# Two expert stages written out as straight code, with one expert-number load per tile on PE

## The chip, the cores and the metric

One core of a Trainium2 chip runs the whole program. The metric is device time in microseconds (us), the median of three runs. Engines: PE (TensorE; PEld is its weight load), DVE (VectorE), ACT (ScalarE), POOL (GpSimd) and SP (SyncE).
## What is computed

Two layers, each an attention block and a mixture-of-experts block with a residual. The expert blocks are what the change touches. `x` has 8 x 256 = 2048 rows of 128. There are 8 experts, each token goes to two of them.

```python
x = x + _L0_xattn_ref(_layernorm(x), ctx, ...)
x = x + _L0_ffn_ref(_layernorm(x), gate_w, w1, w2, w3)
x = x + _L1_xattn_ref(_layernorm(x), ctx, ...)
x = x + _L1_ffn_ref(_layernorm(x), gate_kernel, w0, w1, wo)
...
mult1, mult2, idx = _sparse_mixer_top2(scores, JITTER_EPS)
for e in range(E):
    w_tok = mult1 * (idx[:, 0] == e) + mult2 * (idx[:, 1] == e)
    h = jax.nn.silu(x @ w1[e].T) * (x @ w3[e].T)
    out = out + w_tok[:, None] * (h @ w2[e].T)
```

The second layer's expert block has the same shape (128 to 512 twice, silu times gate, 512 to 128), with top-2 weights from a softmax.

## The kernel before, in words

The program alternates two kinds of stage, with a barrier of all engines between them (`next_phase`, L1567): attention of layer 0, experts of layer 0, attention of layer 1, experts of layer 1. During an attention stage the rows of the tokens are scattered into `rows_in` in HBM, sorted by expert. Each expert stage then runs over SLOTS = 39 tiles of 128 rows (32 full ones and up to 7 more, since a tile holds rows of one expert only). Which expert a tile belongs to is only known at run time: DVE writes the table `expert_of` (39 numbers) and the table `block_of` (where the tile's rows lie). Weights of all eight experts are in SBUF (`w_exp`).

What each engine does for tile t:

- SP (`ffn_sync`, L1268): reads `block_of[t]` into a register and loads the rows into one of four buffers `s_rows` (L1289, L1290). The buffer is free when tile t-4 is transposed and its destinations (`dest_step`) are computed.
- PE (`ffn_tensor`, L1365): transposes the rows (L1381, one matmul); multiplies them by the expert's up and gate weights (L1391, 4 passes of 512 columns, as float32 takes two passes); transposes the hidden tile `s_hid` (L1402, 4); multiplies by the expert's down weights (L1413, 8 passes).
- ACT (`ffn_scalar`, L1334): copies the transposed rows (L1344), copies the transposed hidden tile to `s_hidT` (L1350), applies silu (L1356).
- DVE (`ffn_vector`, L1524): copies the down result to `s_out` (L1537), multiplies silu by gate into `s_hid` (L1542), and computes where each row's result goes (L1549 to L1559).
- POOL (`ffn_gpsimd`, L1314): scatters `s_out` to `results` in HBM (L1327).

The order on PE is written out by hand and software-pipelined. One slot of PE's program is: rows of tile t+1 (L1381), up and gate of tile t (L1391), hidden transposes of tile t-1 (L1402), down of tile t-2 (L1413). DVE's order in a slot is: copy of the down result of t-2, then the hidden tile of t, then its destinations. So the hidden tile of t waits for the down matmuls that stand in the same slot.

It stands twice in a slot: ahead of up and gate (L1385, for tile t) and ahead of down (L1408, for tile t-2). Each matmul that uses the register has a register instruction ahead of it for the address.

All five engines run the stage through the same helper, `run_blocks` (L157). A block is four tiles. Blocks -1 and 0 are straight code, blocks 1 to 8 one hardware loop (`Fori`, L162, 8 iterations, body executed once per four tiles), blocks 9 and 10 straight code. In the loop the number of the tile and the semaphore thresholds are affine in the loop's register, so that some waits compare with a register that an instruction computes first. Outside it they are constants.

Of the kernel before, what the change touches and what calls it, by code (L numbers as in the profile page):

```python
# [22 lines left out]
P = 128  # L23
B, NQ, NK, D = 8, 256, 512, 128
# [5 lines left out]
E, F = 8, 512  # L30
# [93 lines left out]
class Block:  # L124
# [6 lines left out]
    def at(self, f):  # L131

        if self.it is None:
            return f(self.j)
        j = self.layer.loops
        return f(j) + (f(j + 1) - f(j)) * self.it

    def live(self, f, n):
        return self.it is not None or 0 <= f(self.j) < n
# [17 lines left out]
def run_blocks(eng, layer, emit):  # L157

    for j in range(-1, layer.loops):
        emit(Block(layer, j=j))  # L160
    if layer.pairs - 1 - layer.loops > 1:
        with eng.Fori(0, layer.pairs - 1 - layer.loops) as it:  # L162
            emit(Block(layer, it=it))
    else:
        emit(Block(layer, j=layer.loops))
    for j in range(layer.pairs - 1, layer.pairs + layer.tail):
        emit(Block(layer, j=j))

def build(nc, a, out):  # L170

    L = [Layer(0), Layer(1)]
    with ExitStack() as ctx:
# [1078 lines left out]
        class Tiles:  # L1252

            pairs = -(-SLOTS // 4)
            loops = 1
            tail = 1
# [11 lines left out]
        def ffn_sync(sp, n):  # L1268
# [22 lines left out]
            run_blocks(sp, Tiles, emit)  # L1291
# [22 lines left out]
        def ffn_gpsimd(pool, n):  # L1314
# [15 lines left out]
            run_blocks(pool, Tiles, emit)  # L1330
# [3 lines left out]
        def ffn_scalar(act, n):  # L1334
# [22 lines left out]
            run_blocks(act, Tiles, emit)  # L1357
# [7 lines left out]
        def ffn_tensor(pe, n):  # L1365
            z = Z[n]
            pe.wait_ge(w_exp_in, 16 * W_EXP_DMAS[n])

            pe.wait_ge(z["placed"], 2)

            def emit(blk):
                at, live, some = blk.at, blk.live, blk.some
                for q in range(4):

                    t = lambda j: 4 * j + q + 1
                    if live(t, SLOTS):
                        cyc = lambda j: t(j) // 4 + 1
                        pe.wait_ge(z["rows_in"][(q + 1) % 4], at(lambda j: 16 * cyc(j)))
                        if some(t, 1):
                            pe.wait_ge(z["rows_taken"], at(t))  # L1380
                        nc.tensor.transpose(rowsT_ps, s_rows[:, (q + 1) % 4, 0:D], ident[:]).then_inc(z["rows_t"], 1)  # L1381

                    t0 = lambda j: 4 * j + q
                    if live(t0, SLOTS):
                        e = pe.value_load(expert_of[0:1, bass.ds(at(t0), 1)], min_val=0, max_val=E - 1)  # L1385
                        pe.wait_ge(z["rows_taken"], at(lambda j: t0(j) + 1))
                        if some(t0, 2):
                            pe.wait_ge(z["act_done"], at(lambda j: t0(j) - 1))
                            pe.wait_ge(z["hid_done"], at(lambda j: t0(j) - 1))
                        for k, dst in ((0, up_ps[q % 2]), (1, gate_ps[q % 2])):  # L1390
                            ins = nc.tensor.matmul(dst, s_rowsT[:, q % 2, :],  # L1391
                                                   w_exp[:, k, bass.ds(e, 1), :].rearrange("p e f -> p (e f)"),
                                                   start=True, stop=True)
                        ins.then_inc(z["up_done"], 1)

                    t1 = lambda j: 4 * j + q - 1
                    if live(t1, SLOTS):
                        pe.wait_ge(z["hid_done"], at(lambda j: t1(j) + 1))
                        if some(t1, 1):
                            pe.wait_ge(z["hidT_taken"], at(t1))  # L1400
                        for c in range(FC):
                            ins = nc.tensor.transpose(hidT_ps[:, c * P:(c + 1) * P],  # L1402
                                                      s_hid[:, (q + 1) % 2, c * P:(c + 1) * P], ident[:])
                        ins.then_inc(z["hid_t"], 1)

                    t2 = lambda j: 4 * j + q - 2
                    if live(t2, SLOTS):
                        e = pe.value_load(expert_of[0:1, bass.ds(at(t2), 1)], min_val=0, max_val=E - 1)  # L1408
                        pe.wait_ge(z["hidT_taken"], at(lambda j: t2(j) + 1))
                        if some(t2, 2):  # L1410
                            pe.wait_ge(z["out_taken"], at(lambda j: t2(j) - 1))
                        for c in range(FC):
                            ins = nc.tensor.matmul(down_ps[q % 2], s_hidT[:, q % 2, c * P:(c + 1) * P],  # L1413
                                                   w_exp[:, 2, bass.ds(e, 1), c * P:(c + 1) * P
                                                         ].rearrange("p e f -> p (e f)"),
                                                   start=(c == 0), stop=(c == FC - 1))
                        ins.then_inc(z["down_done"], 1)
            run_blocks(pe, Tiles, emit)

# [103 lines left out]
        def ffn_vector(dve, n):  # L1524
# [36 lines left out]
            run_blocks(dve, Tiles, emit)  # L1561
# [93 lines left out]
```

## Time and profile before

| | us |
|---|---|
| median of 3 runs | 1193.82 |
| runs | 1193.38 to 1193.97 |
| span of the profiled execution, first to last instruction | 1191.8 |
| PE busy in it | 1024.8 (86%) |
| DVE busy | 786.2 (66%) |
| ACT busy | 616.9 (52%) |
| POOL busy | 433.8 (36%) |

The profile is one execution, taken by the hardware profiler; its own time is its span, 1191.8, and what lies between the span and the run's measured time is outside the instructions. Matmuls are pipelined and their ends are modelled, so starts tell more than durations: two matmuls that start 0.43 us apart keep the array busy, even where each is given as 0.59 long. A row of the timeline merges neighbours of one kind ("x4"). The bracket at its end is idle time of that engine just before, and the releaser that the profiler's semaphore events point to. "issue" means that nothing it waited for is visible. Register loads, semaphore waits and branches belong to the sequencer and are not counted as busy time of the engine.

### The profile page before, as it was taken

To read this page: it belongs to the slowest core of one execution; us is meant where nothing else is said; L and a number is where in the kernel's file an instruction comes from. 1 tells how busy PE (TensorE), PEld (TensorE's weight loads), DVE (VectorE), ACT (ScalarE), POOL (GpSimd) and SP (SyncE) were. 2 spreads that over 40 slices of the span, in tenths; PEclk is the share of its full clock that TensorE was granted. 3 is DMA by queue.
4 is the path that set the end of the run, shared out by engine and by line. 5 is a ranking of instruction groups with operands and counts; after the bars stand their busy time and mean duration, and the time that the engine had idled before them with its cause. 6 is when DMAs were issued, how large, how long until landed. Compare 5 with 4: busy or idle time off the path is not lost.

```text
span 1191.8 us, 26260 instructions
## 1 busy us (share of the span) xinstructions
PE 1024.8 (86%) x7545; PEld 537.8 (45%) x7546; DVE 786.2 (66%) x2056; ACT 616.9 (52%) x897; POOL 433.8 (36%) x769
## 2 busy tenths in 40 slices
PE   3799999999999999974999945999999995399993
PEld 1244444444444444452666622444444543166662
DVE  4878878888888888535443437778888865444434
ACT  1177776767676766761333321577666673133331
POOL 5253544343434342331222222334355434122221
PEclk9799999999999999996999975899999997699997
DMA  3365452323333333110111133334444400111114
GB/s 88 60 170 130 97 134 49 89 48 86 49 85 49 85 49 77 52 46 23 41 36 38 36 91 58 57 55 82 88 103 95 95 12 21 28 37 38 38 39 117
DMA packets 82664, 79.53 MB, mean 67 GB/s; under 512 B 10553, under 2 KB 74561, under 8 KB 82593
## 3 DMA queue, kind: packets, MB, share of 16 engines
q1 hardware_dynamic: 71184, 45.48, 19.9%
q0 software_dynamic: 11408, 33.15, 9.6%
q8 instruction: 38, 0.62, 0.2%
q14 instruction: 34, 0.27, 0.1%
HBM read 28.09 MB, written 21.60 MB: 42 GB/s over the span
## 4 chain that ended last, share of the span: by engine, by line
PE 70%; DVE 10%; issue 6%; ACT 3%; DMA 3%; POOL 3%; SPq 2%; POOLq 1%; DVEq 0%; ACTq 0%
PE ps L755 15%; PE ps L724 15%; PE ps L738 13%; PE ps L1391 12%; DVE row_max L943 4%; PE ps L1413 4%; PE ps L1402 3%; PE ps L648 2%; ACT s_act L1356 2%; DMA stack<-max_rows 1%; DVE xn L1008 1%; POOLq L1569 1%; PE ps L657 1%; PE ps L654 1%; SPq L1298 1%
## 5 line engine op out<-in xcount | busy, mean ns | idle before, releaser
L943 DVE TENSOR_REDUCE row_max<-ps 128x1 f32<-128x512 f32 x768 | 501.2, 684 | 125.1 <-PE ps L738 120.6
L780 ACT ACTIVATE probs<-ps 128x1024 f32<-128x1024 f32 x384 | 393.1, 1024 | 184.3 <-PE ps L724 182.7
L738 PE MATMUL ps<-stack 96*128 96x512 bf16 x768 | 258.9, 403 | 43.4 <-DVE row_max L943 26.4
L755 PE MATMUL ps<-probs,vpad 128*32 128x256 f32 x3072 | 249.1, 393 | 0.4 <-ACT outT L773 0.3
L724 PE MATMUL ps<-stack 128*128 128x256 bf16 x1536 | 238.1, 278 | 3.4 <-DMA stack<-max_rows 3.4
L724 PEld LDWEIGHTS ps<-stack 128*128 128x128 bf16 x1536 | 120.5, 98 | 173.1 <-issue 119.8
L1391 PE MATMUL ps<-w_exp,s_rowsT 128*128 x312 | 156.5, 625 | 15.2 <-ACT s_rowsT L1344 10.5
L1327 POOL DMA_INDIRECT results<-s_out,s_place x78 | 74.7, 957 | 231.1 <-DVE s_dest L1549 135.7
L738 PEld LDWEIGHTS ps<-stack 96*128 96x128 bf16 x768 | 75.8, 99 | 130.4 <-DVE row_max L943 102.2
L1350 ACT COPY s_hidT<-ps 128x512 f32<-128x512 f32 x78 | 45.6, 585 | 171.0 <-PE ps L1402 171.0
L1537 DVE COPY s_out<-ps 128x128 f32<-128x128 f32 x78 | 22.7, 291 | 137.7 <-PE ps L1413 137.7
L755 PEld LDWEIGHTS ps<-probs,vpad 128*32 128x32 f32 x3072 | 63.7, 108 | 96.1 <-issue 68.5
L1413 PE MATMUL ps<-w_exp,s_hidT 128*128 x624 | 83.8, 278 | 0.9 <-issue 0.5
L1391 PEld LDWEIGHTS ps<-w_exp,s_rowsT 128*128 128x128 f32 x312 | 54.9, 196 | 65.5 <-issue 65.3
L1230 POOL DMA_INDIRECT rows_in<-t_rows,t_pos x64 | 63.7, 996 | 47.2 <-DVE t_pos L920 31.4
L1413 PEld LDWEIGHTS ps<-w_exp,s_hidT 128*128 128x128 f32 x624 | 75.8, 192 | 2.7 <-issue 2.2
L1542 DVE TENSOR_TENSOR s_hid<-ps,s_act 128x512 f32<-128x512 f32 x78 | 53.4, 685 | 9.1 <-ACT s_act L1356 9.1
L1402 PEld LDWEIGHTS ps<-ident,s_hid 128*128 128x128 f32 x312 | 38.7, 141 | 43.3 <-issue 31.9
L1133 POOL CAST max_parts<-row_max 128x16 bf16<-128x16 f32 x48 | 9.4, 197 | 127.9 <-DVE row_max L943 127.9
L1356 ACT ACTIVATE s_act<-ps 128x512 f32<-128x512 f32 x78 | 47.1, 603 | 5.2 <-PE ps L1391 5.2
L1402 PE MATMUL ps<-ident,s_hid 128*128 128x128 f32 x312 | 47.0, 273 | 2.2 <-DVE s_hid L1542 2.0
L1381 PE MATMUL ps<-ident,s_rows 128*128 128x128 f32 x78 | 22.3, 286 | 30.7 <-DMA s_rows<-rows_in 30.7
(200 smaller groups left out, 1009.4 us busy)
## 6 DMA issues: line engine op xcount, KB each, us to landing
stack<-parts SPq DMA_DIRECT2D x192, 64.0 KB
rows_in<-zero_rows POOLq DMA_DIRECT2D x21, 520.0 KB, 5.4
w_exp<-in_L_ffn_w_dram POOLq DMA_DIRECT2D x40, 256.0 KB, 4.6
stack<-parts SPq DMA_DIRECT2D x96, 96.0 KB
stack<-parts SPq DMA_DIRECT2D x192, 32.0 KB
s_rows<-rows_in SPq DMA_DIRECT2D x78, 65.0 KB, 1.8
ctx_sb<-in_ctx_dram SPq DMA_DIRECT2D x16, 256.0 KB, 3.1
w_exp<-results SPq DMA_DIRECT2D x32, 128.0 KB, 2.8
```

Source lines behind the costliest of these rows:

```text
L724: ins = nc.tensor.matmul(score[s % 2][:, i, :], stack[:, slot, 4 * pp + i, kt * P:(kt + 1) * P], stack[:, slot, 4 * pp + i, NK:KQ], start= ...
L738: nc.tensor.matmul(maxs[t], stack[0:MROW, slot, s % 8, NK + t * P:NK + (t + 1) * P], stack[0:MROW, slot, s % 8, 0:NK], start=True, stop=Tr ...
L755: ins = nc.tensor.matmul(oacc[32 * i:32 * i + 32, f, :], vpad[:, f, pp, kt, i, :], probs[:, sp_ % 4, i, :], start=(sp_ % UNIT == 0), stop= ...
L780: nc.scalar.activation(probs[:, s % 4], score[s % 2], ACT.Exp, scale=SCALE).then_inc(z["exp_done"], 1)
L943: nc.vector.tensor_reduce(row_max[:, c2, t, s % 8:s % 8 + 1], maxs[t], axis=AX.X, op=ALU.max, negate=True).then_inc(z["mx_taken"], 1)
L1230: nc.gpsimd.indirect_dma_start(out=rows_in, out_offset=bass.IndirectOffsetOnAxis(ap=t_pos[:, k, t:t + 1], axis=0), in_=t_rows[:, par, t, : ...
L1327: nc.gpsimd.indirect_dma_start(out=results, out_offset=bass.IndirectOffsetOnAxis(ap=s_place[:, i:i + 1], axis=0), in_=s_out[:, q % 2, :], ...
L1356: nc.scalar.activation(s_act[:, q % 2, :], up_ps[q % 2], ACT.Silu).then_inc(z["act_done"], 1)
L1391: ins = nc.tensor.matmul(dst, s_rowsT[:, q % 2, :], w_exp[:, k, bass.ds(e, 1), :].rearrange("p e f -> p (e f)"), start=True, stop=True)
L1402: ins = nc.tensor.transpose(hidT_ps[:, c * P:(c + 1) * P], s_hid[:, (q + 1) % 2, c * P:(c + 1) * P], ident[:])
L1413: ins = nc.tensor.matmul(down_ps[q % 2], s_hidT[:, q % 2, c * P:(c + 1) * P], w_exp[:, 2, bass.ds(e, 1), c * P:(c + 1) * P].rearrange("p e ...
L1542: nc.vector.tensor_tensor(s_hid[:, q % 2, :], gate_ps[q % 2], s_act[:, q % 2, :], ALU.mult).then_inc(z["hid_done"], 1)
```

## The change

The expert stages no longer go through `run_blocks`. A helper emits all blocks of a stage as straight code for SP, ACT, DVE and POOL, so that every tile number and every wait is a constant. PE's code is rewritten as one Python loop over the slots. The order of its matmuls and its waits are the same; the expert's number of tile t+1 is loaded behind the up and gate matmuls of tile t, kept in a register until the down matmuls of that tile, and so loaded once per tile. The attention stages keep their loops.

```diff
-        class Tiles:
-
-            pairs = -(-SLOTS // 4)
-            loops = 1
-            tail = 1
+        def run_tiles(emit):
+
+            for j in range(-1, -(-SLOTS // 4) + 1):
+                emit(Block(None, j=j))
...
-            run_blocks(sp, Tiles, emit)
+            run_tiles(emit)
...
-                    if live(t0, SLOTS):
-                        e = pe.value_load(expert_of[0:1, bass.ds(at(t0), 1)], min_val=0, max_val=E - 1)
-                        pe.wait_ge(z["rows_taken"], at(lambda j: t0(j) + 1))
...
-                    if live(t2, SLOTS):
-                        e = pe.value_load(expert_of[0:1, bass.ds(at(t2), 1)], min_val=0, max_val=E - 1)
-                        pe.wait_ge(z["hidT_taken"], at(lambda j: t2(j) + 1))
...
+            def expert(t):
+
+                return bass.ds(pe.value_load(expert_of[0:1, t:t + 1], min_val=0, max_val=E - 1), 1)
+
+            ids = {}
+            for t in range(-1, SLOTS + 2):
+                if t + 1 < SLOTS:
+                    pe.wait_ge(z["rows_in"][(t + 1) % 4], 16 * ((t + 1) // 4 + 1))
...
+                    nc.tensor.transpose(rowsT_ps, s_rows[:, (t + 1) % 4, 0:D], ident[:]).then_inc(z["rows_t"], 1)
+
+                if 0 <= t < SLOTS:
+                    pe.wait_ge(z["rows_taken"], t + 1)
...
+                    for k, dst in ((0, up_ps[t % 2]), (1, gate_ps[t % 2])):
+                        ins = nc.tensor.matmul(dst, s_rowsT[:, t % 2, :],
+                                               w_exp[:, k, ids[t], :].rearrange("p e f -> p (e f)"), start=True, stop=True)
+                    ins.then_inc(z["up_done"], 1)
+                if t + 1 < SLOTS:
+                    ids[t + 1] = expert(t + 1)
+
+                if 0 <= t - 1 < SLOTS:
+                    pe.wait_ge(z["hid_done"], t)
...
+                if 0 <= t - 2 < SLOTS:
+                    pe.wait_ge(z["hidT_taken"], t - 1)
...
+                        ins = nc.tensor.matmul(down_ps[t % 2], s_hidT[:, t % 2, c * P:(c + 1) * P],
+                                               w_exp[:, 2, ids[t - 2], c * P:(c + 1) * P].rearrange("p e f -> p (e f)"),
+                                               start=(c == 0), stop=(c == FC - 1))
```

The same replacement of `run_blocks(..., Tiles, emit)` stands in `ffn_gpsimd`, `ffn_scalar` and `ffn_vector`.

Two places of PE's program show the move. First a slot in the loop of the program before, from the hidden transposes on (`f_hid_done0` is the semaphore by which DVE says that the hidden tile is ready, L1385 and L1408 are the two loads, "ISA" are register instructions; the further address and matmul rows of down are left out):

```order
L1402 MATMUL ps<-ident,s_hid 128x128 [waits f_hidT_taken0,f_hid_done0]
L1402 MATMUL ps<-ident,s_hid 128x128 x3
L1408 TENSOR_LOAD expert_of
L1408 ISA x2
L1413 ISA [waits f_out_taken0,f_hidT_taken0]
...
L1380 REGISTER_ALU [waits f_rows_in0_0]
L1381 MATMUL ps<-ident,s_rows 128x128 [waits f_rows_taken0]
L1385 ISA
L1385 TENSOR_LOAD expert_of
L1385 ISA x2
L1391 ISA [waits f_hid_done0,f_act_done0,f_rows_taken0]
L1391 MATMUL ps<-w_exp,s_rowsT 128x512
```

And one slot of the changed program, from the rows' transpose on (L1372 is the load):

```order
L1380 MATMUL ps<-ident,s_rows 128x128 [waits f_rows_taken0,f_rows_in0_1]
L1388 ISA [waits f_hid_done0,f_act_done0,f_rows_taken0]
L1388 MATMUL ps<-w_exp,s_rowsT 128x512
L1388 ISA
L1388 MATMUL ps<-w_exp,s_rowsT 128x512
L1372 TENSOR_LOAD expert_of
L1372 ISA x2
L1399 MATMUL ps<-ident,s_hid 128x128 [waits f_hidT_taken0,f_hid_done0]
L1399 MATMUL ps<-ident,s_hid 128x128 x3
L1408 ISA [waits f_out_taken0,f_hidT_taken0]
L1408 MATMUL ps<-w_exp,s_hidT 128x128
```

Both loads stood between the wait on the hidden tile and the next up and gate matmuls; the one that is left stands behind up and gate and ahead of that wait. The register additions for the thresholds (L1380, L1385) are gone.

The second place is the end of a stage, where no rows and no up and gate matmuls are left. PE before, from the last tile's hidden transposes on:

```order
L1402 MATMUL ps<-ident,s_hid 128x128 [waits f_hidT_taken0,f_hid_done0]
L1402 MATMUL ps<-ident,s_hid 128x128 x3
L1408 TENSOR_LOAD expert_of
L1408 ISA x2
L1413 ISA [waits f_out_taken0,f_hidT_taken0]
L1413 MATMUL ps<-w_exp,s_hidT 128x128
```

And PE in the changed program at the same point:

```order
L1399 MATMUL ps<-ident,s_hid 128x128 [waits f_hidT_taken0,f_hid_done0]
L1399 MATMUL ps<-ident,s_hid 128x128 x3
L1408 ISA [waits f_out_taken0,f_hidT_taken0]
L1408 MATMUL ps<-w_exp,s_hidT 128x128
L1408 ISA
```

Here the load between the last hidden transposes and the down matmuls is gone; the number is in a register by then.

## Rows read from the trace of the kernel before

**Rows 1.** Page, part 4: the chain that ended last, by engine.

```profile
PE 70%; DVE 10%; issue 6%; ACT 3%; DMA 3%; POOL 3%; SPq 2%; POOLq 1%; DVEq 0%; ACTq 0%
```

**Rows 2.** Window over the first expert stage: us, busy and (count) of PE, PEld, DVE, ACT, POOL; clock.

```profile
552.00:694.00 142.00, 132.79 (x658) 85.59 (x658) 59.57 (x245) 52.94 (x119) 35.41 (x37) 0.98 0.13 35
```

**Rows 3.** Timeline, PE, loop stretch: start us, us, line, tiles, count [idle before <-releaser].

```profile
598.88 0.27 PE L1381 MATMUL ps<-ident,s_rows 128*128 128x128 f32 x1
598.99 1.88 PE L1391 MATMUL ps<-w_exp,s_rowsT 128*128 x4
600.71 0.60 PE L1402 MATMUL ps<-ident,s_hid 128*128 128x128 f32 x4
601.14 1.14 PE L1413 MATMUL ps<-w_exp,s_hidT 128*128 x8
...
602.63 1.98 PE L1391 MATMUL ps<-w_exp,s_rowsT 128*128 x4 [0.25 <-ACT s_act L1356]
...
605.89 1.90 PE L1391 MATMUL ps<-w_exp,s_rowsT 128*128 x4
...
608.06 1.06 PE L1413 MATMUL ps<-w_exp,s_hidT 128*128 x8
608.95 0.27 PE L1381 MATMUL ps<-ident,s_rows 128*128 128x128 f32 x1
609.95 1.98 PE L1391 MATMUL ps<-w_exp,s_rowsT 128*128 x4 [0.72 <-ACT s_rowsT L1344]
```

**Rows 4.** Timelines of DVE and ACT in the same stretch.

```profile
599.38 0.69 DVE L1542 TENSOR_TENSOR s_hid<-ps,s_act 128x512 f32<-128x512 f32 x1
...
600.74 0.16 DVE L1559 TENSOR_TENSOR s_place<-s_dest,row_spare 128x1 uint32<-128x1 f32 x1
...
602.52 0.68 DVE L1542 TENSOR_TENSOR s_hid<-ps,s_act 128x512 f32<-128x512 f32 x1
...
601.83 0.60 ACT L1356 ACTIVATE s_act<-ps 128x512 f32<-128x512 f32 x1
```

**Rows 5.** PE's sequencer by line, 598.9 to 602.6 us: ns min/median/max, first to last start us.

```profile
L1408 PEldq TENSOR_LOAD <-expert_of x1: 303/303/303, 600.2 to 600.2; - x1
...
L1411 PEldq EVENT_SEMAPHORE  x1: 51/51/51, 600.9 to 600.9; - x1
...
L1385 PEldq TENSOR_LOAD <-expert_of x1: 313/313/313, 601.7 to 601.7; - x1
...
L1389 PEldq EVENT_SEMAPHORE  x1: 51/51/51, 602.4 to 602.4; - x1
```

**Rows 6.** Timeline, PE: first tiles and end of both expert stages.

```profile
561.74 0.66 PE L1402 MATMUL ps<-ident,s_hid 128*128 128x128 f32 x4
...
563.89 1.98 PE L1391 MATMUL ps<-w_exp,s_rowsT 128*128 x4
...
577.49 1.97 PE L1391 MATMUL ps<-w_exp,s_rowsT 128*128 x4
...
687.00 1.98 PE L1391 MATMUL ps<-w_exp,s_rowsT 128*128 x4
...
691.31 0.66 PE L1402 MATMUL ps<-ident,s_hid 128*128 128x128 f32 x4 [1.01 <-DVE s_hid L1542]
692.22 2.41 PE L1413 MATMUL ps<-w_exp,s_hidT 128*128 x16 [0.25 <-issue]
...
1042.56 1.98 PE L1391 MATMUL ps<-w_exp,s_rowsT 128*128 x4 [0.26 <-issue]
...
1165.46 1.98 PE L1391 MATMUL ps<-w_exp,s_rowsT 128*128 x4
```

**Rows 7.** SP's row loads, line 1290: timeline from 598 us, and the line's landing times.

```profile
601.81 35.60 SPq L1290 DMA_DIRECT2D s_rows<-rows_in  x11
...
DMA to landing us min/median/max: 1.7/1.8/1.9
```

**Rows 8.** Page, part 3, an instruction queue: packets, MB, share of 16 engines' span.

```profile
q8 instruction: 38, 0.62, 0.2%
```

More of the change, by code:

```diff
@@ L1329, in emit @@
                             in_=s_out[:, q % 2, :], in_offset=None).then_inc(z["rows_out"][q % 2], 16)
-            run_blocks(pool, Tiles, emit)
+            run_tiles(emit)
             for q in range(2):
@@ L1356, in emit @@
                         nc.scalar.activation(s_act[:, q % 2, :], up_ps[q % 2], ACT.Silu).then_inc(z["act_done"], 1)
-            run_blocks(act, Tiles, emit)
+            run_tiles(emit)
             act.wait_ge(z["route_step"], EXP_AT[n])
@@ L1369, in ffn_tensor @@
             pe.wait_ge(z["placed"], 2)
[L1371 to L1383, printed above, removed]
-                    if live(t0, SLOTS):
-                        e = pe.value_load(expert_of[0:1, bass.ds(at(t0), 1)], min_val=0, max_val=E - 1)
-                        pe.wait_ge(z["rows_taken"], at(lambda j: t0(j) + 1))
[L1387 to L1406, printed above, removed]
-                    if live(t2, SLOTS):
-                        e = pe.value_load(expert_of[0:1, bass.ds(at(t2), 1)], min_val=0, max_val=E - 1)
-                        pe.wait_ge(z["hidT_taken"], at(lambda j: t2(j) + 1))
[L1410 to L1417, printed above, removed]
@@ L1418, in ffn_tensor @@
-            run_blocks(pe, Tiles, emit)
+            def expert(t):
[4 more added lines that the diff above has]
+                    pe.wait_ge(z["rows_in"][(t + 1) % 4], 16 * ((t + 1) // 4 + 1))
+                    if t >= 0:
+                        pe.wait_ge(z["rows_taken"], t + 1)
+                    nc.tensor.transpose(rowsT_ps, s_rows[:, (t + 1) % 4, 0:D], ident[:]).then_inc(z["rows_t"], 1)
+                if 0 <= t < SLOTS:
+                    pe.wait_ge(z["rows_taken"], t + 1)
+                    if t >= 2:
+                        pe.wait_ge(z["act_done"], t - 1)
+                        pe.wait_ge(z["hid_done"], t - 1)
+                    for k, dst in ((0, up_ps[t % 2]), (1, gate_ps[t % 2])):
[6 more added lines that the diff above has]
+                    pe.wait_ge(z["hid_done"], t)
+                    if t >= 2:
+                        pe.wait_ge(z["hidT_taken"], t - 1)
+                    for c in range(FC):
+                        ins = nc.tensor.transpose(hidT_ps[:, c * P:(c + 1) * P],
+                                                  s_hid[:, (t - 1) % 2, c * P:(c + 1) * P], ident[:])
+                    ins.then_inc(z["hid_t"], 1)
+                if 0 <= t - 2 < SLOTS:
+                    pe.wait_ge(z["hidT_taken"], t - 1)
+                    if t >= 4:
+                        pe.wait_ge(z["out_taken"], t - 3)
+                    for c in range(FC):
+                        ins = nc.tensor.matmul(down_ps[t % 2], s_hidT[:, t % 2, c * P:(c + 1) * P],
+                                               w_exp[:, 2, ids[t - 2], c * P:(c + 1) * P].rearrange("p e f -> p (e f)"),
+                                               start=(c == 0), stop=(c == FC - 1))
+                    ins.then_inc(z["down_done"], 1)
+                    del ids[t - 2]
@@ L1560, in emit @@
                                                 ).then_inc(z["dest_step"], 1)
-            run_blocks(dve, Tiles, emit)
+            run_tiles(emit)
             route(dve, n, 2)
```

## The prediction

> **What bounds the kernel now.** I read the chain that ended last first, to see which engine the time goes to: 70% of it is PE and 6% is "issue", time in which an engine waited for nothing the profile shows [rows 1]. The change touches the two expert stages alone, so next came a window over the first of them: PE has work recorded for 132.79 of 142.00 us, at a granted clock of 0.98, while DVE, ACT and POOL are busy 59.57, 52.94 and 35.41 us [rows 2]. PE is the engine to read, and the question is whether its array or its instruction supply sets the pace.
>
> The timeline answers that. Call U the up and gate matmuls of tile t, H the transposes of hid(t-1), D the down matmuls of t-2 and T the transpose of the rows of t+1. In the loop, U starts at 598.99, 602.63, 605.89, 609.95 [rows 3]: steps of 3.64, 3.26 and 4.06, and on average some 3.55 a tile. The array needs less. Where nothing interrupts it, T to U is 0.11, U to H 1.72, H to D 0.43 and D to T 0.89 (the 608.06 and 608.95 rows) [rows 3]: 3.15, or 3.17 with the roundings the other way. I take 3.16 us as the **array's floor** for one tile.
>
> What fills the difference is PE's sequencer. It issues in order and stops at H until hid is ready. hid of the slot that starts at 598.99 waits for the D of that slot (601.14 + 1.14 = 602.28), is computed from 602.52 and ends at 603.20 [rows 3, 4]. The hid before it ended at 599.38 + 0.69 = 600.07, and the next U started at 602.63: 2.56 us. In those 2.56 us the sequencer shows two expert-number loads. The one at 600.2 comes right behind the wait on hid, and the wait of D that follows it stands at 600.9. The second is at 601.7 with the next wait at 602.4 [rows 5]. Each block (the load of 0.30 or 0.31, the bounds check and assert behind it, the address step ahead of it) takes 0.8 us; 2.56 - 1.6 leaves about 1.0 us for the waits and addresses of H, D, T and U.
>
> So there is a **two-tile loop**: U start, D end (+3.29), hid end (+0.92), sequencer (+2.6), U two tiles later. That is 6.8 to 6.9 us, against 2 x 3.16 = 6.32 on the array, and 598.99 to 605.89 is 6.90. The pair of tiles in which the loop branches is worse: 602.63 to 609.95 is 7.32 [rows 3], so the branch and its register arithmetic add 0.42. This is why every second U is late and the one between starts on time. The names that the idle column gives ("<-ACT s_act", "<-ACT s_rowsT") are the last semaphores seen, and not the cause: s_act ended at 602.43 and belongs to a later tile [rows 4].
>
> **The change, part by part.** *The loop goes.* 0.42 us for every four tiles, 8 iterations, 2 stages: 6.7 us at most, counted in the sum below. POOL, SP, ACT and DVE lose their branches and threshold arithmetic too; none of them is what PE waits for here, so I cost that at nothing. SP's cover: after s_place ends at 600.90 SP issues the row load at 601.81, landing 1.8 us later at 603.6 [rows 4, 7], 3.5 us after hid ended at 600.07. The rows are wanted at the T that closes two more slots, 2 x 3.16 - 1.08 - 0.11 = 5.1 us after hid. 1.6 us are left, and if they were used up each further tenth would cost 0.1 us a tile, 7 us in all.
>
> *The load moves and is halved.* Behind U's issue the sequencer does load, check and assert for tile t+1 (0.8 us), then stops at H for hid, as it does now. From hid to the issue of U only about 1.0 us is left, so U is queued at hid + 1.0, and the array wants it 3.16 - 1.08 = 2.08 after hid: U is no longer late. Load included, the sequencer is done 1.8 us after hid, and the next hid comes 3.16 after the last. The cover is 1.3 us; with no cover at all the block would cost 0.8 x 78 = 62 us, with none of it moved nothing changes.
>
> *Who is late next.* hid ends 1.08 us after U starts (600.07 against 598.99) [rows 3, 4], and H is wanted 1.72 after U starts, its weight load one matmul earlier, at 1.29. Margin 0.2. That slot is one where the array ran without a gap, so the measured margin is the one to expect. ACT is nearly as close: s_act ends at 602.43, 0.09 before hid starts [rows 4].
>
> *Straight code has to be fetched.* The trace has tiles whose code runs for the first time: those from 563.89 to 577.49 take 13.60 / 4 = 3.40 us [rows 6], below the loop's 3.55, so I price fetching at nothing, with the bound under the rivals. [...]
>
> *Sum.* First stage, tile 3 to tile 38: 687.00 - 563.89 = 123.11 us now, 35 x 3.16 = 110.6 then: -12.5. Second stage, 1165.46 - 1042.56 = 122.90 [rows 6]: -12.3. Tile 3 itself: H at 561.74, U at 563.89, 2.15 later; without the load D follows H at once and U comes about 0.5 + 0.89 + 0.11 = 1.5 later: -0.65, the same in both stages. End of a stage: D of tile 37 starts 0.91 after the last H, of which 0.4 is the load, and the two last D take 2.41 where 16 passes at 0.111 and one tail make 2.06 [rows 6]; the last D also waits for ACT's copy, so I take -0.7, not -0.75. The first three tiles run at half clock and are bound by the array: nothing. In all 24.8 + 1.3 + 1.4 = **27.5 us**. The profiled span of 1191.8 would become 1164.3; the median of 1193.82 lies 2.0 above that span, and I let this offset stand: **1166.3 us**.
>
> **The rivals.**
> *Another chain binds just above the floor.* The margin of 0.2 at H, or ACT's 0.09, is too thin, and H waits a little on every tile. For: all margins are measured on slots that follow a late one, never on two early ones in a row. Against: nothing in the slot of 598.99 stalled. A tile of 3.25 to 3.30 gives 70 x 0.09 to 70 x 0.14, 6 to 10 us back: 1172 to 1176.
> *The load does not get out of the way.* Say the sequencer cannot run so far ahead of the array, and the load still stands before the next U. Then only the loop goes: 3.45 a tile, half of the 6.90 above, so 35 x 3.45 = 120.75 and -2.4 and -2.15 in the two stages: about 1189. Against: at present the sequencer reads the number at 600.2, while the matmuls of U (from 598.99, 1.88 long) are still running [rows 3, 5].
> *Slower: the fetch of straight code.* PE now executes 11 different tiles' code in a stage and repeats 4 of them; after the change 39, so 28 more a stage, 56 in all. If each cost more than 27.5 / 56 = 0.49 us in stalls, the kernel would be slower than before; at 0.8 us it would stand near 1211. A packet of the one instruction queue takes 0.2% of 16 engines' 1191.8 us, over 38: 1.0 us [rows 8], so it would need one exposed packet for every two tiles, on PE or on an engine PE waits for. For: the other four engines also get straight code. Against: the 3.40 us of the first-run tiles [rows 6]. Partly exposed, it lands in the same place as the first rival.
>
> **Chances.** The array's floor (1163 to 1169) 0.72; another chain, or fetches partly exposed (1169 to 1177) 0.17; only the loop goes (1180 to 1190) 0.05; fetches that eat the gain 0.02, and more than the gain 0.04. About 0.2%, 2.4 us, can be told from no change. So faster 0.94, within 0.2% 0.02, slower 0.04. The range reaches from 1163.0 (3.15 a tile, the larger gains at both ends, and a little from the engines I priced at nothing) to 1174.0, well into the first rival.
>
> **What would show it.** Right: in the changed profile U follows U by 3.15 to 3.20 us on every tile, with no alternation; the sequencer's loads stand during U, half as many as now; D follows the last H by about 0.5. The idle time ahead of U's weight loads goes from a step on every second tile to none. Wrong: steps above 3.25 with PE waiting at H on hid (first rival), an alternation that stays (second), gaps at PE with every semaphore already set, at even distances in code (third).

## The result, and the profile after

| | before | after |
|---|---|---|
| median of 4 runs, us | 1193.89 | 1165.05 |
| runs, us | 1193.38 to 1194.1 | 1164.04 to 1165.48 |
| profiled execution: span, us | 1191.8 | 1162.4 |
| PE busy in it, us | 1024.8 | 1008.2 |

The ratio of the times is 0.976, with a 95% interval of 0.9746 to 0.9774: 2.4% faster, 28.8 us. The forecast was 1166.3 in 1163.0 to 1174.0. The profiled execution took 1164.04 us.

The page of the changed kernel, first the two instruction queues of its part 3 (packets, MB, share of 16 engines' span), then the chain of part 4:

```profile
q8 instruction: 48, 0.79, 0.3%
q14 instruction: 43, 0.35, 0.1%
...
PE 73%; DVE 11%; issue 4%; DMA 3%; POOL 3%; ACT 2%; SPq 2%; POOLq 1%; DVEq 0%; ACTq 0%
```

"issue" fell from 6% to 4% of the whole span and PE rose from 70% to 73% [rows 1]. The same chain inside the windows over the first expert stage, before (552 to 694 us) and after (552 to 679 us), shows the change more plainly:

```profile
by line: PE ps L1391 52.1%; PE ps L1413 14.6%; PE ps L1402 12.5%; issue 8.3%; ACT s_act L1356 7.0%; PE ps L1381 2.0%; ACT s_rowsT L1344 1.5%; DVE s_hid L1542 1.0%; ACTq L162 0.7%; ACT s_hidT L1350 0.3%; ACTq L1341 0.2%; ACTq L1343 0.1%
```

```profile
by line: PE ps L1388 52.6%; PE ps L1408 26.8%; PE ps L1399 13.8%; PE ps L1380 3.5%; DMA s_rows<-rows_in 1.5%; DVE s_hid L1536 1.1%; ACT s_act L1355 1.0%; issue 0.9%; DVE s_out L1531 0.2%; ACT s_hidT L1349 0.0%
```

There "issue" fell from 8.3% to 0.9%, and PE's matmuls are 97% of what is left. The price is 10 more instruction packets on the first queue, 48 against 38 [rows 8], and 9 more on the second, 43 against 34.

The window over the first expert stage of the changed kernel (us, busy and count of PE, PEld, DVE, ACT, POOL; clock, DMA share, GB/s):

```profile
552.00:679.00 127.00, 125.52 (x662) 84.57 (x662) 60.76 (x247) 52.12 (x119) 35.51 (x38) 0.99 0.15 40
```

PE is busy 125.52 of 127.00 us, where it was 132.79 of 142.00 [rows 2]. From the start of the first up and gate matmuls to the end of the last down matmuls the two stages took 142.01 and 141.31 us, and now take 126.33 and 126.02.

PE's timeline in the changed kernel, in the stretch of [rows 3] (start us, us, line, tiles, count):

```profile
599.50 1.88 PE L1388 MATMUL ps<-w_exp,s_rowsT 128*128 x4
601.22 0.60 PE L1399 MATMUL ps<-ident,s_hid 128*128 128x128 f32 x4
601.65 1.06 PE L1408 MATMUL ps<-w_exp,s_hidT 128*128 x8
602.54 0.27 PE L1380 MATMUL ps<-ident,s_rows 128*128 128x128 f32 x1
602.65 1.88 PE L1388 MATMUL ps<-w_exp,s_rowsT 128*128 x4
...
605.81 1.88 PE L1388 MATMUL ps<-w_exp,s_rowsT 128*128 x4
```

U starts at 599.50, 602.65, 605.81: steps of 3.15 and 3.16, no alternation, no bracket of idle time. Before, the steps were 3.64, 3.26 and 4.06 [rows 3].

DVE's timeline at the same place, hid alone:

```profile
599.81 0.69 DVE L1536 TENSOR_TENSOR s_hid<-ps,s_act 128x512 f32<-128x512 f32 x1
...
602.97 0.69 DVE L1536 TENSOR_TENSOR s_hid<-ps,s_act 128x512 f32<-128x512 f32 x1
```

PE's sequencer in the slot of 599.50, line by line (ns, first to last start):

```profile
L1406 PEldq EVENT_SEMAPHORE  x1: 51/51/51, 600.6 to 600.6; - x1
...
L1386 PEldq EVENT_SEMAPHORE  x1: 51/51/51, 601.3 to 601.3; - x1
...
L1372 PEldq TENSOR_LOAD <-expert_of x1: 302/302/302, 601.7 to 601.7; - x1
...
L1397 PEldq EVENT_SEMAPHORE  x1: 51/51/51, 602.5 to 602.5; - x1
```

hid ended at 599.81 + 0.69 = 600.50. At 600.6 the sequencer is at the wait of D, at 601.3 at the wait of U, at 601.7 at the load, at 602.5 at the next wait on hid, which ends at 603.66. So from the wait of U to the start of its matmuls (601.3 to 602.65) there is more than 1 us to spare, the load lies in that time, and the sequencer then stands idle for over 1 us at H.

Where each stage begins its fourth tile and where it ends, PE's timeline after:

```profile
560.10 0.66 PE L1399 MATMUL ps<-ident,s_hid 128*128 128x128 f32 x4
...
561.60 1.88 PE L1388 MATMUL ps<-w_exp,s_rowsT 128*128 x4
...
672.03 1.88 PE L1388 MATMUL ps<-w_exp,s_rowsT 128*128 x4
...
676.25 0.66 PE L1399 MATMUL ps<-ident,s_hid 128*128 128x128 f32 x4 [1.01 <-DVE s_hid L1536]
676.74 2.08 PE L1408 MATMUL ps<-w_exp,s_hidT 128*128 x16
```

Tile 3 to tile 38 is 672.03 - 561.60 = 110.43 us, against 123.11 [rows 6]. The last 16 passes of D take 2.08 in one piece instead of 2.41.

### The profile page after: what moved, and what is told of

It is laid out like the page before. It is cut to its first block, busy times and chain, and to the rows that moved or that the text cites. A ratio compares the mean times of both kernels' runs of the same rounds, so it can differ in the third digit from the quotient of the medians.

```text
span 1162.4 us, 24846 instructions
## 1 busy us (share of the span) xinstructions
PE 1008.2 (87%) x7545; PEld 535.3 (46%) x7545; DVE 788.9 (68%) x2056; ACT 615.0 (53%) x897; POOL 433.6 (37%) x769
## 4 chain that ended last, share of the span: by engine, by line
PE 73%; DVE 11%; issue 4%; DMA 3%; POOL 3%; ACT 2%; SPq 2%; POOLq 1%; DVEq 0%; ACTq 0%
PE ps L724 15%; PE ps L755 15%; PE ps L738 13%; PE ps L1388 11%; PE ps L1408 6%; DVE row_max L943 5%; PE ps L1399 3%; PE ps L648 2%; DMA stack<-max_rows 1%; POOLq L1563 1%; DVE xn L1008 1%; PE ps L657 1%; PE ps L654 1%; DVE x_all L572 1%; PE ps L1380 1%
## 5 line engine op out<-in xcount | busy, mean ns | idle before, releaser
L1388 PE MATMUL ps<-w_exp,s_rowsT 128*128 x312 | 149.5, 603 | 0.0
L1408 PE MATMUL ps<-w_exp,s_hidT 128*128 x624 | 82.4, 275 | 0.0
L1408 PEld LDWEIGHTS ps<-w_exp,s_hidT 128*128 128x128 f32 x624 | 75.8, 192 | 0.1
L1380 PE MATMUL ps<-ident,s_rows 128*128 128x128 f32 x78 | 22.0, 282 | 31.1 <-DMA s_rows<-rows_in 31.1
```

The costliest lines, as they stand in the source:

```text
L1388: ins = nc.tensor.matmul(dst, s_rowsT[:, t % 2, :], w_exp[:, k, ids[t], :].rearrange("p e f -> p (e f)"), start=True, stop=True)
L1408: ins = nc.tensor.matmul(down_ps[t % 2], s_hidT[:, t % 2, c * P:(c + 1) * P], w_exp[:, 2, ids[t - 2], c * P:(c + 1) * P].rearrange("p e f ...
```

## The experiments

e1, e2, e3 and e8 ran on one chip, where the kernel before had a median of 1193.59 us (7 runs); n2, n3, v1 and the changed kernel again on another (1194.75); e3 and e8 again on a third (1194.61). All diffs are against the changed kernel unless said otherwise. The theory: PE's sequencer sets the pace before, through the loads between hid and U and through the branch; with both gone the array does. The rivals: the straight code alone is worth it, or one load is; or straight code has a price that is hidden in the sum.

**Straight code, both loads at their old places (e1).**

```diff
                 if 0 <= t < SLOTS:
+                    ids[t] = expert(t)
                     pe.wait_ge(z["rows_taken"], t + 1)
...
-                if t + 1 < SLOTS:
-                    ids[t + 1] = expert(t + 1)
...
                 if 0 <= t - 2 < SLOTS:
+                    ids[t - 2] = expert(t - 2)
                     pe.wait_ge(z["hidT_taken"], t - 1)
```

> All engines straight, constant waits, but both expert loads of a tile stand where they stood before (one ahead of up and gate, one ahead of down). My theory: the two loads are in the 2.56 us between the hidden tile and the next up and gate issue, the two-tile loop stays at about 6.9 us, so the tile takes 3.43 to 3.45 us, every second step late, and the time is 1184 to 1189. Rival (the hardware loop was the main cost, its branch and register thresholds): steps of 3.16 to 3.25 and a time under 1172.

Measured: 1185.95 us (1182.89 to 1188.42), ratio 0.9932 (0.9908 to 0.9956). The stages took 136.47 and 135.77 us. PE's timeline, U alone:

```profile
599.86 1.98 PE L1389 MATMUL ps<-w_exp,s_rowsT 128*128 x4 [0.16 <-ACT s_act L1355]
...
603.11 1.91 PE L1389 MATMUL ps<-w_exp,s_rowsT 128*128 x4
...
606.60 1.98 PE L1389 MATMUL ps<-w_exp,s_rowsT 128*128 x4
...
609.85 1.88 PE L1389 MATMUL ps<-w_exp,s_rowsT 128*128 x4
```

Steps of 3.25 and 3.49: without a loop the alternation stays, 6.74 a pair. So the two-tile loop through the sequencer is real and is not the branch. A pair without a branch took 6.90 before [rows 3]; the 0.16 between them is what straight code saves even there. What such a pair no longer has on PE's sequencer is the threshold arithmetic and the address step ahead of each load. The two stages are 11.1 us shorter by this; in the profiled execution (span 1185.0) 4.3 of them are lost again outside the stages, 2.7 ahead of the first and 1.5 between the two, in code that the edit does not touch.

**The loop kept, the loads moved behind U (e2).** Against the kernel before: at the top of a block of four tiles the first number is loaded, the others behind U, and D takes the number from a register (two of four from a second load, since this program keeps no number from one block to the next). That makes six loads in a block where there were eight.

```diff
+                ids, down_id = {}, None
+                if live(lambda j: 4 * j, SLOTS):
+                    ids[0] = expert(lambda j: 4 * j)
...
-                        e = pe.value_load(expert_of[0:1, bass.ds(at(t0), 1)], min_val=0, max_val=E - 1)
...
+                    if q < 3 and live(lambda j: 4 * j + q + 1, SLOTS):
+                        ids[q + 1] = expert(lambda j: 4 * j + q + 1)
+                    if q < 2 and live(lambda j: 4 * j + q - 2, SLOTS):
+                        down_id = expert(lambda j: 4 * j + q - 2)
...
-                        e = pe.value_load(expert_of[0:1, bass.ds(at(t2), 1)], min_val=0, max_val=E - 1)
+                        e = down_id if q < 2 else ids[q - 2]
```

> The hardware loop stays on all engines; in it the loads stand behind up and gate, but for the number of a block's first tile, which is loaded at the top of each block of four, and tiles whose register cannot cross the branch are loaded a second time behind up and gate (two loads there in two of four tiles, 1.0 + 1.6 us, still under 3.16). My theory: three steps of four at 3.16, the one with the branch has 1.0 + 0.8 + 0.42 = 2.2 to 2.3 us where 2.08 are free, so about 0.2 us late; 16 branches, 3 us over the change: 1167 to 1170. Rival (straight code itself is needed): each branch shows in full, 0.4 us or more, or all waits against registers cost: 1172 to 1185.

Measured: 1169.42 us (1167.67 to 1170.48), ratio 0.9792 (0.9776 to 0.9809). PE's timeline, U alone:

```profile
592.11 1.98 PE L1397 MATMUL ps<-w_exp,s_rowsT 128*128 x4
...
595.37 1.88 PE L1397 MATMUL ps<-w_exp,s_rowsT 128*128 x4
...
598.52 1.88 PE L1397 MATMUL ps<-w_exp,s_rowsT 128*128 x4
...
601.68 1.88 PE L1397 MATMUL ps<-w_exp,s_rowsT 128*128 x4
...
605.08 1.98 PE L1397 MATMUL ps<-w_exp,s_rowsT 128*128 x4
```

Four tiles take 605.08 - 592.11 = 12.97, against 4 x 3.16 = 12.64. The branch with the load behind it costs 0.33 per block of four and nothing else remains in the steps: the 24.2 us that this kernel gains come from the loads alone. The two parts don't add: straight code saves 11.1 us in the stages as long as the loads hold the pace, and only 16 x 0.33 = 5.3 (an estimate from these steps) once they don't.

**One load per tile, at the old place between T and U (e3).**

```diff
                 if 0 <= t < SLOTS:
+                    ids[t] = expert(t)
                     pe.wait_ge(z["rows_taken"], t + 1)
...
-                if t + 1 < SLOTS:
-                    ids[t + 1] = expert(t + 1)
```

> As the change, but the one load of a tile stands between the rows' transpose and the up and gate matmuls, so behind the wait on the hidden tile. My theory: from the hidden tile to the issue of up and gate it is 1.0 + 0.8 = 1.8 us, less than the 2.08 us the array leaves, so the step stays at 3.16 and the time at 1164 to 1167; dropping one load is enough. Rival (the load has to stand ahead of the wait on the hidden tile): steps over 3.2 on every second tile and a time of 1172 or more.

Measured: 1169.86 us (1168.24 to 1171.85), ratio 0.9802 (0.9785 to 0.982), above the forecast by some 3 us. Most steps are 3.16, but a few are not. PE's timeline around the first of these:

```profile
617.74 1.88 PE L1389 MATMUL ps<-w_exp,s_rowsT 128*128 x4
...
620.79 0.27 PE L1380 MATMUL ps<-ident,s_rows 128*128 128x128 f32 x1
621.44 1.98 PE L1389 MATMUL ps<-w_exp,s_rowsT 128*128 x4 [0.38 <-ACT s_rowsT L1343]
```

T is on time at 620.79 and U comes 0.65 later instead of 0.11. The sequencer's load in that slot, and the DMA view of 617.0 to 619.7 us (queue: packets, MB, share; issue: KB, us to landing):

```profile
L1372 PEldq TENSOR_LOAD <-expert_of x1: 302/302/302, 620.5 to 620.5; - x1
```

```profile
q8 instruction: 1, 0.02, 2.7%
...
s_rows<-rows_in SPq DMA_DIRECT2D x1, 65.0 KB, 3.4
```

The row load took 3.4 us to land, where 1.8 is usual [rows 7], in the window in which an instruction packet was fetched; the next row load, with no such packet beside it, landed in 1.8. T waits for the rows, the load stands behind T in the sequencer and starts at 620.5, and U behind the load is late. So in straight code some row loads land late, and the place of the expert-number load decides whether PE is late with them. The same thing happens in the changed kernel; its DMA view of 614.0 to 617.5 us:

```profile
q8 instruction: 1, 0.02, 2.5%
...
s_rows<-rows_in SPq DMA_DIRECT2D x1, 65.0 KB, 3.0
```

There U starts at 615.29 and 618.45, 3.16 apart: no load stands between T and U, and the late landing is absorbed.

**Straight code on PE alone (e8).** SP, POOL, ACT and DVE keep their loops.

```diff
-            run_tiles(emit)
+            run_blocks(sp, Tiles, emit)
```

(and the same for `pool`, `act` and `dve`)

> As the change on PE; SP, ACT, DVE and POOL keep their hardware loops and register thresholds. My theory: PE's array sets the pace, the four others have slack (at least 0.2 us on the way to the hidden transposes, 1.6 us on the row loads), so the step stays at 3.16 and the time at 1164 to 1167. Rival (part of the gain came from those four): every fourth step is longer by up to 0.4 us, 16 times, 1168 to 1172.

Measured: 1164.07 us (1162.51 to 1165.65), ratio 0.975 (0.9733 to 0.9766), steps of 3.16 but for two in the first stage (3.19 and 3.25). The changed kernel stands at 0.976: the straight code of the other four engines is worth nothing that can be measured. The page has 48 packets on the first instruction queue and 34 on the second, so the 10 more of the first come with PE's straight code and the 9 more of the second with that of the other four.

**e3 and e8 once more, on a third chip.** e3 was 5.8 us above e8, though in the profiled executions its stages were as long (127.51 and 127.59 us, against 127.68 and 127.43).

> The same kernel as before: one load per tile, between the rows' transpose and up and gate. Its stages were as long as those of the kernel with straight code on PE alone (127.51 and 127.59 against 127.68 and 127.43 us), yet its median was 5.8 above that kernel's, and its first up and gate matmuls started at 554.84 against 552.66. If that is scatter between executions: a median within 2 us of the other kernel's on the same chip, and the first up and gate anywhere from 552.5 to 555. If it belongs to the program (its code's place, as the attention code is the same): again 4 to 6 us above, and the first up and gate at 554.5 to 555.2. In both cases stages of 127 to 128.5 us with a few steps of 3.5 to 3.7.

> The same kernel as before: straight code on PE alone, the other four engines with loops. Theory: steps of 3.16, stages of 126 to 128 us by the clock of their first 9 us, a median of 1163 to 1166. If the place of the program's code sets the attention stages, the first up and gate again start at 552.4 to 553.0; if it is scatter between executions, anywhere from 552.5 to 555.

Measured: e3 1170.18 us (1169.84 to 1171.02), ratio 0.9796 (0.9779 to 0.9812); e8 1165.28 us (1162.46 to 1167.42), ratio 0.9759 (0.9743 to 0.9775). e3 is 4.9 above again, but its first U stands at 553.61 and not at 554.84, so neither expectation holds as a whole. Its stages were 128.75 and 129.32 us now, e8's 126.22 and 127.23. PE's timeline of e3 here shows a late U once more, with the row load ahead of it landing in 3.3 us:

```profile
1102.93 0.27 PE L1380 MATMUL ps<-ident,s_rows 128*128 128x128 f32 x1
1103.50 1.98 PE L1389 MATMUL ps<-w_exp,s_rowsT 128*128 x4 [0.29 <-ACT s_rowsT L1343]
```

What the clock of the first tiles does not blur is the 35 steps from the hidden transposes of tile 2 to those of tile 37: 111.51, 110.95, 111.32 and 112.62 us in e3's four stages, against 110.43 to 110.56 in e8's four. That is 1.1 a stage on average, or 2.3 us of the 5. The load's old place is not free, though e3's expectation had it so: where the rows come late, U comes late. The other 3 us or so lie in the first tiles and outside the stages, and what sets them stays open.

**The load done twice, and three times, behind U (n2, n3).** This uses up the cover on purpose.

```diff
-                    ids[t + 1] = expert(t + 1)
+                    for _ in range(2):
+                        ids[t + 1] = expert(t + 1)
```

(`range(3)` in n3)

> As the change, with the load behind up and gate done twice for the same tile. In the changed kernel's trace the sequencer is done with one load about 1.97 us after the hidden tile is ready, and the next hidden tile comes 3.16 after the last; a second load of 0.79 makes 2.76. My theory (cover of 1.2 us): nothing changes, steps of 3.16, 1164 to 1167. Rival (a load behind up and gate costs something even where it is covered, by holding the queue or the port of the memory): each costs some 0.05 us or more a tile, 1169 or more.

> As the change, with the load done three times. My theory: 1.97 + 2 x 0.79 = 3.55 us from one hidden tile to the point where the sequencer can issue the next hidden transposes, more than 3.16, so the sequencer sets the pace with steps of 3.5 to 3.55 on every tile, no alternation, and 1187 to 1193. Rival (the array's queue holds enough work to hide it): steps at 3.16 to 3.2 and under 1169.

Measured: 1168.41 us (1166.79 to 1169.47), ratio 0.9786 (0.977 to 0.9802) with two; 1174.65 us (1174.29 to 1175.76), ratio 0.9837 (0.982 to 0.9853) with three. With two the 35 steps between the hidden transposes of tiles 2 and 37 took 110.43 and 110.62 us, as with one load (110.43), which speaks against the rival's 0.05 a tile. The median is above the forecast all the same, 2.3 us over the changed kernel's on the same chip, and most of it lies outside the stages, which were 127.66 and 126.94 us against 126.61 and 127.23. What it is stays open. With three, PE's timeline and the sequencer:

```profile
601.17 1.88 PE L1388 MATMUL ps<-w_exp,s_rowsT 128*128 x4
602.93 0.63 PE L1400 MATMUL ps<-ident,s_hid 128*128 128x128 f32 x4
...
604.40 1.88 PE L1388 MATMUL ps<-w_exp,s_rowsT 128*128 x4
```

```profile
L1372 PEldq TENSOR_LOAD <-expert_of x3: 296/296/300, 600.9 to 602.2; - x3
```

Three loads start between 600.9 and 602.2, so one block takes 0.64 us, and this step becomes 3.23. The steps of that stage lie between 3.16 and 3.43 without a regular alternation, on average 113.45 / 35 = 3.24. The sequencer sets the pace again, as the theory says, but much less than forecast, because a block is cheaper than the 0.8 that I had read. With 0.64 the rest of the sequencer's round is 3.24 - 3 x 0.64 = 1.32; two loads then need 2.60 and one 1.96, both under the floor of 3.16.

**The changed kernel again (after_again)**, beside n2 and n3.

> The changed kernel once more, beside the others on this chip. In its first profile the two stages gained 15.7 and 15.3 us where the steps and the drain account for 13.5; the rest lay in the first three tiles, where the granted clock of the first 9 us was 0.83 and 0.86 against 0.67 and 0.74 before. My theory: that is where the clock happens to rise, not the change; this profile will show other values of the clock there (0.67 to 0.86) and the first three steps will follow it, and 1163.5 to 1166. Rival (the change itself wakes the clock earlier): the clock is above 0.8 in both stages again.

Measured: 1166.07 us (1163.96 to 1166.35), ratio 0.9764 (0.9748 to 0.978), at the upper end of the forecast. The first 9 us of a stage differ between executions. Windows over these, first stage, of the kernel before:

```profile
552.62:561.62 9.00, 9.00 (x18) 3.88 (x18) 4.68 (x17) 3.09 (x6) 0.00 (x0) 0.67 0.06 15
```

of the changed kernel, first execution:

```profile
552.49:561.49 9.00, 8.93 (x32) 4.58 (x32) 5.78 (x22) 4.24 (x9) 0.00 (x0) 0.83 0.09 21
```

of e8:

```profile
552.66:561.66 9.00, 8.93 (x21) 3.89 (x20) 5.53 (x20) 3.55 (x7) 0.00 (x0) 0.69 0.09 23
```

and of e8 run again:

```profile
552.37:561.37 9.00, 8.93 (x33) 4.69 (x33) 5.83 (x22) 4.36 (x9) 0.00 (x0) 0.84 0.10 22
```

The granted clock there is 0.67, 0.83, 0.69 and 0.84, a mix of the two levels of 1.2 and 2.4 GHz; in the changed kernel run again it was 0.79, and 0.73 in its second stage, where the kernel before had 0.74. One and the same kernel, e8, has 0.69 in one execution and 0.84 in the other, and goes from the first U to U of tile 3 in 10.33 and in 8.99 us. So the clock there is not set by the change, and the rival, above 0.8 in both stages again, falls.

**A faster version (v1).** If the array is the bound, work on the array is what can still be taken away. The up and gate matmuls are turned round: the expert's weights are stationary and the rows move, so hid comes out transposed and H is not needed. The expert's number is only known in a register, and the stationary operand stands at a fixed address in this version (another way was not tried), so ACT, which no longer copies the transposed hid, copies the tile's weights to a fixed place (`s_w`, a view of a buffer that the stage leaves free).

```diff
+                        e = act.value_load(expert_of[0:1, bass.ds(at(t), 1)], min_val=0, max_val=E - 1)
+                        nc.scalar.copy(s_w[:, (q + 1) % 2], w_exp[:, 0:2, bass.ds(e, 1), :].rearrange("p k e f -> p (k e) f")
+                                       ).then_inc(z["w_copied"], 1)
...
+                    pe.wait_ge(z["w_copied"], t + 1)
...
-                        ins = nc.tensor.matmul(dst, s_rowsT[:, t % 2, :],
-                                               w_exp[:, k, ids[t], :].rearrange("p e f -> p (e f)"), start=True, stop=True)
+                        for c in range(FC):
+                            ins = nc.tensor.matmul(dst[:, c * P:(c + 1) * P],
+                                                   s_w[:, t % 2, k, c * P:(c + 1) * P],
+                                                   s_rowsT[:, t % 2, :], start=True, stop=True)
...
-                        ins = nc.tensor.transpose(hidT_ps[:, c * P:(c + 1) * P],
-                                                  s_hid[:, (t - 1) % 2, c * P:(c + 1) * P], ident[:])
```

> Beyond both kernels: with the array at its floor only less work on it can help. Up and gate are computed transposed (the expert's weights stationary in 16 passes of 128 columns instead of 4 passes of 512), so the hidden tile comes out as down needs it, and the four hidden transposes and ACT's copy of them go. [...] My theory: the floor becomes 0.11 + 16 x 0.1115 + 0.89 = 2.79 us, ACT is busy 0.27 + 1.1 + 0.6 = 2.0 us of it, steps of 2.8, some of them 0.3 to 0.6 longer where a fetch of code delays a row load (the row loads keep 0.9 us of slack), 1135 to 1143. Rival (another chain takes over: ACT's weight copy or DVE's way to the hidden tile): steps of 3.0 or more, 1152 or more; or no gain at all, 1163 to 1167.

Measured: 1140.42 us (1139.18 to 1145.13), ratio 0.9559 (0.9533 to 0.9584): 54 us under the kernel before, 26 under the changed kernel run beside it. PE's timeline, ACT's copy and a window over the first stage:

```profile
602.49 1.95 PE L1391 MATMUL ps<-s_rowsT,probs 128*128 128x128 f32 x16
604.27 1.06 PE L1403 MATMUL ps<-w_exp,s_hid 128*128 x8
...
605.28 1.95 PE L1391 MATMUL ps<-s_rowsT,probs 128*128 128x128 f32 x16
```

```profile
600.53 1.05 ACT L1349 COPY probs<-w_exp 128x1024 f32 x1 [0.37 <-issue]
```

```profile
554.00:667.00 113.00, 112.45 (x973) 111.54 (x973) 57.86 (x241) 75.57 (x118) 35.43 (x37) 0.98 0.16 43
```

A step is 2.79 here; a few are longer, up to 3.10. The up and gate matmuls take about as long in 16 passes as in 4 (U to D 1.78, where U to H was 1.72), and what goes is H's 0.43. ACT's busy time rises to 75.57 of 113.00 us, which it can carry.

## Why the prediction was right

**The floor of 3.16.** Right on every tile from tile 3 on; 35 steps took 110.43 and 110.44 us, where 110.6 was forecast. Tile 3 to 38 gave -12.7 and -12.5, for -12.5 and -12.3.

**The two-tile loop, and the load out of the way.** Right. e1 shows the alternation without a branch, e2 takes the loads out of the loop and keeps the branch, and the alternation goes. The sequencer's rows show the load behind U with time to spare. The rivals in which another chain binds, or only the loop goes, fall by the steps of 3.16.

**The size of a load.** The step that failed: "Each block ... takes 0.8 us", carried over from the loop to straight code. PE's sequencer at L1408 in the kernel before, in the stretch of [rows 5]:

```profile
L1408 PEldq FUSED_REGOPS  x2: 42/96/151, 600.1 to 600.6; - x2
```

The first of the two is the address step, ahead of the load at 600.2; with it, the block up to the wait at 600.9 is 0.8. In straight code the place in the table is a constant and this step is gone, as is the one of L1385, which stands above among the additions for the thresholds. There n3 measured 0.64 a block. On the other side, the 1.0 for the rest of the sequencer's work was too small, since it ends where U starts; the whole round in n3 leaves 1.32 beside the loads. For one load the two errors cancel: a cover of 3.16 - 1.96 = 1.2, for 1.3, so the forecast did not suffer. n3's expectation, which multiplied the block, came out 12 to 18 us too high. The rival "only the loop goes" was off as well: it stood at 1189 with 4.6 saved in the stages, and e1, which is that case, saved 11.1 there and stands at 1185.95, because I credited straight code with the 0.42 of the branch alone and not with the 0.16 of a pair without one.

**Tile 3.** Exactly as forecast: H at 560.10, U at 561.60, 1.50 later, where 2.15 stood before [rows 6].

**The first three tiles.** "bound by the array: nothing" was wrong for this execution. From the first U to U of tile 3 the kernel before took 11.27 and 10.77 us, the changed one 9.11 and 8.79: -2.16 and -1.98, of which tile 3 explains 0.65 each. The rest is the granted clock, 0.83 against 0.67 in the first stage. In e8, at 0.69 and 0.70, the same stretch took 10.33 and 10.20, -0.9 and -0.6. So 1.2 to 1.5 us a stage came with the clock of that execution, which is luck and no merit of the change.

**The ends of the stages.** -0.85 in both (from U of tile 38 to the end, 7.63 to 6.79 us), for -0.7.

**What was given back.** Between the stages, from the end of D in the first to U in the second, 338.55 us instead of 337.16, +1.4; 0.3 behind the last D (19.01 for 18.71), and 0.1 less ahead of the first U. The change does not touch this code. Attention stages put the first U of stage one anywhere from 552.4 to 555.3 us over the executions of this study, and the gap between the stages was 335.96 to 340.14. The changed kernel run again had a gap of 336.37, so the +1.4 is scatter and no price of the change.

**The sum.** Steps 0.34 better than forecast, starts 2.84, ends 0.29, given back 1.56: 1.91 better than the forecast's 1164.3, and the span is 1162.4. The median stands at 1165.05, which is 2.65 above that span and not the 2.0 that the forecast kept. Its distance from the forecast, 1.25 us, is smaller than the terms that cancel in it, so that closeness is in part luck; the 25.1 us of the steps are not.

**Straight code at no price.** Right for the sum, incomplete as a mechanism. PE fetches 10 more packets and no step of the changed kernel from tile 3 on is longer for it. The Trainium skill (Runtime: NRT & Kernel Launch, section Instruction fetch mechanics) calls the cost of crossing the boundary of a 16 KiB block of code "mostly hidden". The steps of the changed kernel agree, 3.15 to 3.16 us throughout. In e3 a late step stands behind such a fetch and a row load that lands late beside it (3.4 us against 1.8), a way of being exposed that the prediction did not have. The rival in which fetches eat the gain falls.

**The margin of 0.2 at H.** It held: no step of the changed kernel waits at H in the steady part. hid ends 1.00 after U starts (600.50 against 599.50), and H follows at 1.72.

## What to carry to other kernels

An engine that shows 90% busy can still be paced by its instruction queue (here 132.79 of 142.00 us): look for steps that alternate, and count what the sequencer has to issue between the wait that ends last and the work that is late. Moving register loads from behind that wait to ahead of it was worth 24.2 us here with the loop kept (e2), and unrolling alone 7.6 (e1). Dropping one of the two loads and leaving the other in its old place, in straight code, was worth nearly as much, 23.7 (e3), so it is the sum of the work behind the wait that counts; the move added some 5 us more. Of the five engines only PE, whose sequencer is on the chain, gained by being unrolled. Once the array sets the pace, the next gain is in its work: dropping the transposes by turning the operands round gave another 26 us.

## What the runs showed that I had not expected

Row loads land late when an instruction packet of 16 KB is fetched beside them. With PE's code straight, PE fetches a packet every 17 us or so. The first instruction queue over the first expert stage, before (552 to 694 us) and after (552 to 679 us):

```profile
q8 instruction: 2, 0.03, 0.1%
```

```profile
q8 instruction: 7, 0.11, 0.4%
```

In the changed kernel, from 575 to 672 and from 1040 to 1136 us, every row load that took 2.3 us or more to land (2.8, 3.0, 2.8, 2.3 and 2.9) had such a packet start within a microsecond of its issue; but for two of 2.2, the others whose landing the trace gives took 1.7 to 2.0, as before [rows 7]. In e1 the longest landing was 3.7 us, in e3 3.4.

The traces of seven executions with straight code on all engines (the changed kernel twice, e1, e3 twice, n2 and n3) give the landing of 479 row loads. For 44 of them a packet of that queue started 0 to 1.2 us after the load was issued, and all 44 took 2.3 to 3.6 us to land. They took longer the later the packet came: a median of 2.4 us where it came within 0.3 us of the issue, and 3.3 where it came 0.9 to 1.2 behind it. Of the 410 that had no such packet from 1.0 us ahead of the issue to 1.2 behind it, 397 landed within 2.1 us, and six took 2.3 or more. So the landing goes with the packet. What the two share was not tried, and no kernel moved a packet to see its load become punctual.

The clock of the first 9 us of a stage is not a property of the kernel: 0.69 and 0.84 in two executions of e8, worth 1.3 us (10.33 against 8.99 to U of tile 3). A gain of that size at the start of a stage should be looked at in a second execution before it is put down to an edit.
